# Turning the second norm behind the first weighted values, and spacing the gathers and scatters

### What is the reference?

```python
x = x + tanh(g_xattn[0]) * L0_xattn(layernorm(x), ctx_1024, mask0)   # softmax attention, 16 heads, 77 keys
x = x + tanh(g_ffn[0])   * L0_ffn(layernorm(x))                      # top 2 of 8 experts, F = 1024, gelu
x = x + tanh(g_xattn[1]) * L1_xattn(layernorm(x), ctx_1024, mask1)
x = x + tanh(g_ffn[1])   * L1_ffn(layernorm(x))                      # real(ifft(fft(x) @ w)) + bias

router_logits = x @ gate_w.T
probs = softmax(router_logits); topw, sel = top_k(probs, 2)
gu = einsum('th,efh->etf', x, gate_up_w); hact = up * gelu(gate)
out = einsum('eth,te->th', einsum('etf,ehf->eth', hact, down_w), combine)
```

### What does the change do?

TensorE turns the second norm of batch b-1 directly behind the first weighted values of batch b, ahead of the third and fourth largest-score products instead of behind them. GpSimd's four indirect transfers of a step are no longer issued in one go behind the two roots. In layer 0 one scatter stands between the roots and three wait until ScalarE has copied the turned norm. In layer 1 one gather is issued once the second scores are formed, one behind the first root, and two wait for that copy. For this the places of batch b+4 are recalled on VectorE just ahead of the normalising in the step of b, instead of those of b+3 at the start of it; a spare entry in the table covers the batch behind the last. Operations on the scratch `slots` otherwise only get `[:, 0:NB]`, and the calls outside the steps are renamed.

```diff
@@ scratch for the recalled places
-        slots = sb("slots", [P, NB, QT * 2], I32)
+        slots = sb("slots", [P, NB + 1, QT * 2], I32)
@@ GpSimd
-            def scatter(b, t):
-
-                if t == 0:
-                    wait_apart(pool, s.placed, b.i + 1)
-                    if isinstance(b.i, int) and b.i == 0:
-                        pool.wait_ge(s.short_zeroed, 16 * E)
-                for k in range(2):
-                    pool.indirect_dma_start(
-                        out=xs_d, out_offset=bass.IndirectOffsetOnAxis(
-                            ap=slot[:, b.par, 2 * t + k:2 * t + k + 1], axis=0),
-                        in_=h2[:, b.par, t], in_offset=None).then_inc(s_scat[b.par], 16)
-
-            def gather(b):
-
+            def scatter(b, n):
+
+                pool.indirect_dma_start(
+                    out=xs_d, out_offset=bass.IndirectOffsetOnAxis(ap=slot[:, b.par, n:n + 1], axis=0),
+                    in_=h2[:, b.par, n // 2], in_offset=None).then_inc(s_scat[b.par], 16)
+
+            def scatter_ready(b):
+                wait_apart(pool, s.placed, b.i + 1)
+                if isinstance(b.i, int) and b.i == 0:
+                    pool.wait_ge(s.short_zeroed, 16 * E)
+
+            def gather(b, n):
+
+                pool.indirect_dma_start(
+                    out=yg[:, b.par, n // 2, n % 2], out_offset=None, in_=ys_d,
+                    in_offset=bass.IndirectOffsetOnAxis(
+                        ap=slot[:, b.par, n:n + 1], axis=0)).then_inc(s_gat[b.par], 16)
+
+            def gather_whole(b):
                 wait_apart(pool, s.places_recalled, b.i + 1)
-                for t in range(QT):
-                    for k in range(2):
...
+                for n in range(2 * QT):
+                    gather(b, n)
 
             def step(b, front, tail, pre, ld):
...
                 late = b.layer == 0 and not (isinstance(b.i, int) and b.i < 2)
+                part = ld and b.layer == 1
+                if part:
+                    wait_apart(pool, s.places_recalled, b.i + 4)
+                    wait_apart(pool, s.scores, GS * b.n + 2)
+                    gather(b.after(3), 0)
                 if tail:
                     ln_root(1, s.root_after, s.variance_after, pv)
+                if part:
+                    gather(b.after(3), 1)
+                if late:
+                    scatter_ready(b.after(-2))
+                    scatter(b.after(-2), 0)
                 if pre:
                     root(b.after(2))
-                if ld and b.layer == 1:
-                    gather(b.after(3))
-                if late:
-                    for t in range(QT):
-                        scatter(b.after(-2), t)
+                if (part or late) and tail:
+                    wait_apart(pool, s.normed_after_high, pv.n + 1)
+                for n in range(2 * QT):
+                    if part and n >= 2:
+                        gather(b.after(3), n)
+                    if late and n >= 1:
+                        scatter(b.after(-2), n)
@@ VectorE, step
-                if ld and b.layer == 1:
-                    recall(b.after(3))
                 if pre and b.layer == 0:
                     mask_flags(b.after(2))
...
                     else:
                         finish(pv)
+                if ld and b.layer == 1:
+                    recall(b.after(4))
                 normalise(b)
@@ VectorE, setup: the spare entry is zeroed once, and recall(at(1, 3)) stands ahead of layer 1's steps
+            dve.memset(slots[:, NB], 0)
...
             combine(at(1, 2))
+            recall(at(1, 3))
             steps(dve, 1, step)
@@ TensorE, step
                     top_scores(nx, 0)
                     top_scores(nx, 1)
                 values(b, 0)
-                if front:
-                    top_scores(nx, 2)
-                values(b, 1)
-                if front:
-                    top_scores(nx, 3)
                 if tail:
                     if front:
                         pe.wait_ge(s.values_spread, KC * nx.n + 1)
                     t_h2(pv)
+                if front:
+                    top_scores(nx, 2)
+                values(b, 1)
+                if front:
+                    top_scores(nx, 3)
                 if front:
                     top_scores(nx, 4)
                     top_scores(nx, 5)
```

More of the change, by code:

```diff
@@ L633, in root @@
                 ln_root(0, s.root, s.variance, b)
-            def scatter(b, t):
-                if t == 0:
-                    wait_apart(pool, s.placed, b.i + 1)
-                    if isinstance(b.i, int) and b.i == 0:
-                        pool.wait_ge(s.short_zeroed, 16 * E)
-                for k in range(2):
-                    pool.indirect_dma_start(
-                        out=xs_d, out_offset=bass.IndirectOffsetOnAxis(
-                            ap=slot[:, b.par, 2 * t + k:2 * t + k + 1], axis=0),
-                        in_=h2[:, b.par, t], in_offset=None).then_inc(s_scat[b.par], 16)
-            def gather(b):
-                wait_apart(pool, s.places_recalled, b.i + 1)
-                for t in range(QT):
-                    for k in range(2):
[L652 to L656, removed]
+            def scatter(b, n):
[12 more added lines that the diff above has]
+            def gather_whole(b):
+                wait_apart(pool, s.places_recalled, b.i + 1)
+                for n in range(2 * QT):
+                    gather(b, n)
             def step(b, front, tail, pre, ld):
@@ L698, in _ @@
             for i in (14, 15):
-                for t in range(QT):
-                    scatter(at(0, i), t)
+                scatter_ready(at(0, i))
+                for n in range(2 * QT):
+                    scatter(at(0, i), n)
             pool.wait_ge(s.fourier_product, 3)
@@ L716, in _ @@
             wait_apart(pool, s.expert_rows_stored, (tend + 1) * 16)
-            gather(at(1, 0))
+            gather_whole(at(1, 0))
             root(at(1, 0))
-            gather(at(1, 1))
-            gather(at(1, 2))
+            gather_whole(at(1, 1))
+            gather_whole(at(1, 2))
             root(at(1, 1))
@@ L1283, in _ @@
             ch.link(dve.tensor_scalar(shift[:], ntf[:], float(S), -float(CAP), ALU.mult, ALU.add))
-            ch.link(dve.tensor_copy(slotx[:], slots[:].rearrange("p b k -> p (b k)")))
+            ch.link(dve.tensor_copy(slotx[:], slots[:, 0:NB].rearrange("p b k -> p (b k)")))
             n = NB * QT * 2
@@ L1293, in _ @@
             ch.link(dve.tensor_tensor(slotz[:], slotx[:], slott[:], ALU.add))
-            ch.link(dve.tensor_copy(slots[:].rearrange("p b k -> p (b k)"), slotz[:]))
+            ch.link(dve.tensor_copy(slots[:, 0:NB].rearrange("p b k -> p (b k)"), slotz[:]))
             ch.link(dve.memset(wone[:], 0.0))
@@ L1605, in step @@
                 values(b, 0)
+                if tail:
+                    if front:
+                        pe.wait_ge(s.values_spread, KC * nx.n + 1)
+                    t_h2(pv)
                 if front:
@@ L1610, in step @@
                     top_scores(nx, 3)
-                if tail:
-                    if front:
-                        pe.wait_ge(s.values_spread, KC * nx.n + 1)
-                    t_h2(pv)
                 if front:
```

### What does the profiler show before the change?

The page is one execution under the profiler, slowest core; times in us unless marked ns, Lnnn a source line. Parts: engine busy times, 40 slices in busy tenths (PEclk is TensorE's granted clock), DMA queues, the critical chain, the costliest instruction groups (busy, mean ns, idle before and its releaser), DMA issues.

```text
span 1262.7 us, 34202 instructions
## 1 busy us (share of the span) xinstructions
PE 1187.5 (94%) x11636; PEld 995.5 (79%) x11636; DVE 890.1 (70%) x2612; ACT 570.5 (45%) x1165; POOL 265.5 (21%) x374
## 2 busy tenths in 40 slices
PE   4899999997899999999999999999998999999996
PEld 3688888886788888888887888888886788777784
DVE  4698888896565765856756666675556788778873
ACT  4576666664322422424224242422224666566663
POOL 5034444444300000000000000000003444344410
PEclk9999999998899999999999999999998999999998
DMA  9444444455430220221411313111103222222210
GB/s 292 165 138 154 151 149 149 147 168 182 166 110 33 71 97 25 92 66 35 133 33 59 100 59 100 34 34 34 41 33 93 66 85 85 87 82 84 92 31 26
DMA packets 81590, 119.32 MB, mean 94 GB/s; under 512 B 27229, under 2 KB 49645, under 8 KB 79468
## 3 DMA queue, kind: packets, MB, share of 16 engines
q1 hardware_dynamic: 63740, 60.97, 15.4%
q0 software_dynamic: 12592, 48.00, 11.7%
q10 hardware_dynamic: 5184, 9.44, 1.9%
HBM read 64.46 MB, written 47.19 MB: 88 GB/s over the span
## 4 chain that ended last, share of the span: by engine, by line
PE 81%; DVE 8%; issue 4%; ACT 2%; SPq 2%; DMA 1%; POOL 0%; ACTq 0%; DVEq 0%; POOLq 0%
PE bank L1714 30%; PE bank L1727 15%; PE bank L1541 7%; PE bank L1475 6%; PE bank L1397 5%; PE bank L1528 3%; PE bank L1417 3%; PE bank L1458 3%; PE bank L1460 2%; PE bank L1481 2%; PE bank L1552 1%; PE bank L1539 1%; PE bank L1443 1%; PE bank L1501 1%; DVE att L1064 1%
## 5 line engine op out<-in xcount | busy, mean ns | idle before, releaser
L1714 PE MATMUL bank<-tiles,we 128*128 128x256 f16 x3456 | 414.8, 273 | 9.7 <-issue 8.7
L1714 PEld LDWEIGHTS bank<-tiles,we 128*128 128x128 f16 x3456 | 336.0, 98 | 59.0 <-issue 19.5
L915 ACT ACTIVATE tiles<-bank 128x256 f32<-128x256 f32 x288 | 110.3, 383 | 361.3 <-PE bank L1714 350.3
L1327 DVE SCALAR_TENSOR_TENSOR tiles<-bank,tiles 128x256 f32<-128x256 f32 x288 | 121.8, 423 | 181.7 <-ACT tiles L915 180.6
L1727 PE MATMUL bank<-we,tiles 128*128 128x256 f16 x1728 | 231.1, 273 | 6.2 <-DVE tiles L1331 5.2
L1727 PEld LDWEIGHTS bank<-we,tiles 128*128 128x128 f16 x1728 | 162.8, 98 | 39.0 <-DVE tiles L1331 16.7
L1475 PE MATMUL bank<-qT,kbd 128*128 128x256 f16 x960 | 150.5, 274 | 2.7 <-issue 2.0
L1051 DVE TENSOR_REDUCE bm<-bank 128x4 bf16<-128x308 f32 x256 | 116.6, 473 | 23.2 <-PE bank L1460 15.0
L1333 DVE TENSOR_TENSOR tiles<-tiles 128x256 f16<-128x256 f32 x288 | 122.6, 426 | 9.8
L456 DVE TENSOR_TENSOR pr<-pr 128x512 f16<-128x512 f32 x160 | 108.2, 681 | 18.3 <-ACT pr L777 15.4
L1475 PEld LDWEIGHTS bank<-qT,kbd 128*128 128x128 f16 x960 | 92.4, 98 | 19.6 <-issue 3.3
(11 more groups left out here) (189 smaller groups left out, 1643.8 us busy)
## 6 DMA issues: line engine op xcount, KB each, us to landing
expert_out<-zeros SPq DMA_DIRECT2D x16, 896.0 KB
tiles<-expert_in SPq DMA_DIRECT2D x37, 256.0 KB, 2.6
wes<-in_guT POOLq DMA_DIRECT2D x9, 1024.0 KB, 5.2
expert_out<-tiles ACTq DMA_DIRECT2D x36, 256.0 KB, 2.0
pr<-in_guT POOLq DMA_DIRECT2D x7, 1024.0 KB, 5.1
yg<-in_dnT POOLq DMA_DIRECT2D x7, 1024.0 KB, 6.5
xin<-in_x SPq DMA_DIRECT2D x16, 256.0 KB
xb<-in_x SPq DMA_DIRECT2D x16, 256.0 KB, 2.7
```

The lines of the kernel that those rows point to most:

```text
L915: act.activation(ge[:, fc % 2], bank[1 + fc % 3][:, 0:S], ACT.Gelu, scale=INV).then_inc(s.gelu, 1)
L1327: dve.scalar_tensor_tensor(a32[:, fc % 2], bank[1 + fc % 3][:, S:2 * S], INV, ge[:, fc % 2], ALU.mult, ALU.mult).then_inc(s.product, 1)
L1714: last = pe.matmul(bank[1 + fc % 3][:, half * S:(half + 1) * S], gate_up[:, par, c, i, col:col + P], xT[:, j, c], start=n == 0, stop=n == 5)
```

### What were the times without the change?

| what | us |
|---|---|
| three runs, median | 1265.71 |
| lowest, highest | 1262.01, 1266.93 |
| the profiled execution, and its span | 1264.29, 1262.7 |
| busy: TensorE matmuls | 1187.5 (94%) |
| busy: VectorE | 890.1 (70%) |
| busy: ScalarE | 570.5 (45%) |
| busy: GpSimd | 265.5 (21%) |
| TensorE busy from 150.00 to 200.00 (layer 0's steps) | 48.75 of 50 |
| TensorE busy from 1050.00 to 1100.00 (layer 1's steps) | 48.67 of 50 |
| chain that ended last: TensorE, VectorE | 81%, 8% of the span |
| mean granted TensorE clock | 0.985 |

### What happened to the run time?

The kernel now needs 0.69% more time.

The changed kernel takes 1273.03 us (median of ten runs, 1271.78 to 1277.73) against 1265.61 us for the one before (ten runs). The ratio is 1.0069, with a 95% interval of 1.0053 to 1.0084: slower by 0.7%. The ratio is that of the fast runs and not the quotient of the two medians, which is 1.0059. The profiled execution took 1275.92 us, span 1274.4 us.

A forecast was written before the change was run, and what follows sets the result against it. The prediction took TensorE to bound the kernel, busy for over 97% of the time in the attention stages. Its terms of -1.5 and +1.7 us summed to nothing, giving 1265.5 us, range 1260 to 1270.

The forecast's parts named there:

- a gain of up to 1.5 us: Both attention stages: turning the second norm before the third largest-score product wins at most about 0.05 us a step, 29 steps.
- back to back for 2.05 us: Layer 0, VectorE: four reductions run from 166.08 to 168.13, the sixth product starting straight behind at 168.18, so idle time moves there.
- a wait read as 0.17 us: Layer 0, TensorE: the wait before the third largest-score product, 0.17 us, which the earlier turn fills with useful work.
- The recall: VectorE: recalled places (0.16 us) move just ahead of normalising the attended rows; thirteen steps times about 0.13 us give +1.7 us.
- The gathers: Last gather issued about 1.5 us sooner, so VectorE's 0.39 us wait for its rows goes; TensorE gets nothing from it.
- the strongest way to a faster kernel: GpSimd issues beside the reductions slow VectorE; spacing them returns some 0.25 us in 29 steps, about 1258 us; faster: chance 0.17.

### Why was the prediction wrong?

The prediction was 1265.5 us with no difference, from a gain of up to 1.5 us by turning the second norm earlier and a loss of 1.7 us by recalling the places just ahead of the normalising. The kernel came out 0.7% slower, 1273.03 against 1265.61 us.

**The main cause.** The early turn of the second norm takes 0.43 us of TensorE and stands between the products of the largest scores, whose reductions on VectorE release the products after next. In a layer 1 step of the changed kernel VectorE idles 0.51 us for the third product, the fourth reduction starts 2.04 us behind the step's zeroing product (the product with the zeros that opens the weighted values once in each step) instead of 1.63, and TensorE idles 0.17 and 0.30 us ahead of the fifth and sixth product, with no work between them. A layer 1 step grew from 17.29 to 17.76 us, a layer 0 step from 16.27 to 16.37. With the turn alone moved, in the kernel before, the step was 17.69 us and the ratio 1.0063; with it put back in the changed kernel, 17.38 us and 0.9986.

**The step that failed.** The prediction said that VectorE runs the four reductions back to back for 2.05 us, so that the sixth product starts at the same time whatever the turn does. The row of 2.05 us is one merged row for four instructions, and it hid that VectorE was waiting already. Two reductions whose products are both ready take 0.86 us together, 0.38 us from start to start, which makes 1.62 us for four (3 x 0.38 + 0.48). The 2.05 us hold about 0.4 us of short waits for products: in layer 1 before, the third reduction started at 1087.11 and its product's record ended at 1087.08; the fourth at 1087.68, and that record ended at 1087.64. So VectorE was not working without a pause through the four reductions, which would have left the time of the fourth untouched; it was a link in a chain of product, reduction, product, and a later product makes what hangs on it later. That is borne out in the other direction too: with the second weighted values no longer between the third and fourth products of the kernel before, the four reductions of a layer 0 step took 1.86 us instead of 2.05, and the step fell from 16.27 to 16.08 us. The prediction also put a turn of 0.43 us into a wait read as 0.17 us and took the rest to vanish ahead of the sixth product.

The Trainium skill, page "Perfetto Trace Analysis", section "Per-engine timelines", says that a VectorE instruction's record runs on until its writes are acknowledged, while the next may begin its reads once the one before is done executing. The trace agrees: the records of 0.48 us overlap and start 0.38 us apart. By it the mean duration of a merged row is no measure of the engine's pace.

**The second error: one layer read for both.** The rows for the turn came from layer 0 alone. There the first reduction starts 0.34 us behind the zeroing product and TensorE waits for its end, so the third product started 0.86 us behind before and 1.02 us after: the wait took up most of the turn, and the product came 0.16 us late. In layer 1 the first reduction starts at 0.06 us and nothing holds the third product; it started at 0.60 us before and 1.01 after, 0.41 us late. With the turn alone moved, a layer 0 step grew by 0.13 us and a layer 1 step by 0.40.

**What the step follows.** In all eight traces it is the start of the eighth and last reduction, counted from the zeroing product: the turn of the mask, ScalarE's copy of it and the products with the mask come behind it. The table gives the means of the middle steps, as differences from the kernel before in us (4.95 and 5.73 for the eighth reduction, 16.27 and 17.29 for the step).

| kernel | layer 0: eighth reduction, step | layer 1: eighth reduction, step |
|---|---|---|
| changed | +0.15, +0.10 | +0.40, +0.47 |
| turn put back | 0, 0 | +0.01, +0.08 |
| turn alone moved, in the kernel before | +0.17, +0.13 | +0.40, +0.40 |
| changed, turn behind the third product | +0.44, +0.45 | +0.45, +0.52 |
| turn put back, recall behind the normalising | +0.01, -0.03 | +0.01, +0.01 |
| second weighted values ahead, in the kernel before | -0.18, -0.19 | +0.05, +0.05 |
| changed, third weighted values ahead of the sixth product | +0.15, +0.11 | +0.10, +0.17 |

In layer 1 the four kernels that have the recall ahead of the normalising (changed, turn put back, turn behind the third product, third weighted values ahead) lie 0.07 us over their eighth reduction, the others at it: that is the recall. In layer 0 the two agree to 0.05 us.

**That it is the pause and not the turn** was shown by filling it: in the changed kernel, with the third weighted values (0.31 us) put ahead of the sixth product, that product kept its time of 2.58 us, the layer 1 step fell from 17.76 to 17.46 us, which is 0.30 of the 0.47 us, and the kernel took 1268.04 us, 0.36% over the one before. In layer 0 the same edit won nothing (16.38 us). There VectorE works on with no wait labelled in the trace from the third reduction to the copy of the logits, and the last reduction starts 0.15 us later than in the kernel before, with the gap filled as without, though with it filled its product is issued 0.21 us earlier than before. That VectorE's work sets that step is an inference from this; no run shortened that work by itself.

**The recall** was seen rightly and sized too high. Forecast were 0.13 us in each of thirteen steps, 1.7 us; with the recalled places ahead of the normalising or behind it the step was 17.38 or 17.30 us, so 0.08 us and about 1 us in all.

**The gathers** went as forecast. The last gather of a step ends 4.51 us behind the zeroing product, 6.47 before, so 1.96 us sooner where about 1.5 were forecast; VectorE's wait of 0.39 us for its rows has gone, and nothing followed: with GpSimd's spacing alone a step is 17.30 us, 17.29 before. So the strongest way to a faster kernel that the prediction named, 0.25 us a step from spacing the issues, does not exist in the steps. The two kernels with that spacing and the turn in its old place have ratios of 0.9986 to the one before, with intervals that end at 0.9998 and 0.9999 (by the medians they are 0.13% and 0.06% under it). Their steps are shorter by 0.03 us at most, so whether this small gain is real, and where it lies, stays open.

**The busy share did not show the loss.** TensorE's matmuls read 94% of the span before and after, and their busy time rose from 1187.5 to 1194.6 us with the same 11636 of them. The weight loads' share fell from 79% to 78%. The Trainium skill, page "Perfetto Trace Analysis", section "Identifying the Most-Contended Engine", calls the matmul share a poor measure for pipelined instructions, and names the share of peak arithmetic and that of the weight loads instead. The trace agrees for layer 1: from 1020 to 1190 us the matmuls' busy time fell from 165.71 to 163.64 of 170 us, and that of the loads from 136.02 to 130.70. It is no measure of the step all the same: over the seven middle steps of layer 0 the loads were busy 92.48 of 114.60 us in the changed kernel and 94.80 of 114.62 us with the gap filled, at the same length.

### What carries over to other kernels?

When two engines hand products and reductions back and forth over two buffers, other work between two products is only free if it fits the time that the consumer needs anyway; put it where the producer must wait (ahead of the fifth or sixth product here), and issue the products that the consumer is short of first. Don't take a merged row of n instructions for back-to-back work: compare its length with a pair whose inputs were both ready, and read the start of each against the end of its input's record. Do it in each stage: here TensorE already waited for the first reduction in one layer, which took up most of the delay, and in the other, where the reductions started 0.28 us earlier, it was passed on whole. Then follow the last link of the chain: the start of the last reduction moved with the length of the step in every order that was run.

### What did the runs show of the hardware?

Reductions of 128x308 out of the accumulation banks have a record of 0.47 to 0.48 us each, but two that are both ready take 0.85 to 0.86 us, so each costs VectorE about 0.38 us; with the second product arriving late the same pair takes 1.05 us and carries no idle label. TensorE's pauses of 0.17 and 0.30 us carried no label in its matmul rows either, where a record of 0.30 us belongs to a product issued 0.13 us before the next one could go; the weight loads' rows showed them, as 0.33 and 0.46 us of waiting for the reductions. From the issue of a product's second matmul to the start of the reduction that waits for it took 0.33 us (1087.35 to 1087.68, 1110.29 to 1110.62).
